# Patch embedding of a vision tower: every group in two halves, half image slots given back early, fourth columns on three engines, third channel in 32 rows

## The edit

All 16 units are halves of a group (256 patches), and the ring has eight places of half the width instead of four. SyncE loads half a slot as soon as the copies of the unit that was in it are done. The fourth columns of pieces 0, 2 and 6 are copied by ScalarE, of 1, 3 and 5 by GpSimd, of piece 4 by VectorE. The third channel is loaded into 32 partitions, four rows ahead of the patch included (their weights are zero), and the zero fill of rows 0 to 3 is gone. GpSimd issues the load of the expert weights after its copies of unit 3, and zeroes the Toeplitz blocks after the copies of the last unit instead of those of the last group but one.

```diff
-RING = 4
+RING = 8
 HT = GT // 2
-UNITS = [(g, a, b) for g in range(NG) for a, b in (((0, HT), (HT, GT)) if g in (0, NG - 1) else ((0, GT),))]
+UNITS = [(g, a, a + HT) for g in range(NG) for a in (0, HT)]
...
-        ring = sb("ring", [P, RING, PQ, GT])
+        ring = sb("ring", [P, RING, PQ, HT])
...
-                for c in range(C):
-                    rows = to[LOW:P // 4] if c == C - 1 else to[P // 4 + c:TOP:2]
-                    eng.dma_start(rows, x_src[g * GI + i, c]).then_inc(images_loaded[g % 2][half], 16)
+                for c in range(C - 1):
+                    eng.dma_start(to[P // 4 + c:TOP:2], x_src[g * GI + i, c]).then_inc(images_loaded[g % 2][half], 16)
+                low = bass.AP(x.tensor, offset=x.offset + (((g * GI + i) * C + C - 1) * IMG - LOW) * IMG,
+                              ap=[[IMG, P // 4], [PATCH * IMG, NP], [1, IMG]])
+                eng.dma_start(to[0:P // 4], low).then_inc(images_loaded[g % 2][half], 16)
...
-        def by_vector_too(p):
-
-            return p in (2, 5)
+        EXTRAS = "ACT", "POOL", "ACT", "POOL", "DVE", "POOL", "ACT"
...
-        def wait_for_copies(eng, g):
-
-            copied = units_until(g) * NPC
+        def wait_for_copies(eng, m):
+
+            copied = (m + 1) * NPC
             eng.wait_ge(mains_ready, copied)
-            eng.wait_ge(extras_by_scalar, extras_before(copied, False))
-            eng.wait_ge(extras_by_vector, extras_before(copied, True))
+            for by in ("ACT", "DVE", "POOL"):
+                eng.wait_ge(extras_ready[by], extras_before(copied, by))
...
-                if g < 2:
-                    eng.wait_ge(gap_zeroed[g][half], 1)
...
             for g in range(2, NG):
-                wait_for_copies(sp, g - 2)
                 for half in range(2):
+                    wait_for_copies(sp, 2 * (g - 2) + half)
                     load_images(sp, g, half)
...
-            zero_gap(pool, 0, 1)
-            pool.wait_ge(patch_weights_turned, NCK)
-            for half in range(2):
-                zero_gap(pool, 1, half)
-
+            def pool_extras(m):
+                g, t0, t1 = UNITS[m]
+                wait_for_images(pool, g, t0, t1)
+                for p in range(NPC):
+                    n = m * NPC + p
+                    if EXTRAS[p] == "POOL":
+                        if n >= RING:
+                            pool.wait_ge(pieces_used, n - RING + 1)
+                        extra(pool.tensor_copy, n, g, t0, t1, p, extras_by_gpsimd)
+
+            pool.wait_ge(rings_zeroed, 1 + RING)
+            for m in range(4):
+                pool_extras(m)
...
-            pool.wait_ge(rings_zeroed, 1 + RING)
-            wait_for_copies(pool, NG - 2)
+            for m in range(4, len(UNITS)):
+                pool_extras(m)
+            wait_for_copies(pool, len(UNITS) - 1)
...
-                    if by_vector_too(p):
+                    if EXTRAS[p] != "ACT":
                         continue
...
-                if g == NG - 2:
+                if (g, t1) == (NG - 2, GT):
                     expert_weights_high_parts()
...
-            zero_gap(dve, 0, 0)
...
-                    if by_vector_too(p):
+                    if EXTRAS[p] == "DVE":
                         extra(dve.tensor_copy, n, g, t0, t1, p, extras_by_vector)
...
-                    if by_vector_too(p):
-                        pe.wait_ge(extras_by_vector, extras_before(n + 1, True))
-                    else:
-                        pe.wait_ge(extras_by_scalar, extras_before(n + 1, False))
+                    pe.wait_ge(extras_ready[EXTRAS[p]], extras_before(n + 1, EXTRAS[p]))
```

More of the change, by code:

```diff
@@ L202, in build @@
         rings_zeroed = sem("rings_zeroed")
-        gap_zeroed = [[sem(f"gap_zeroed_{slot}_{half}") for half in range(2)] for slot in range(2)]
         prepared_by_vector = sem("prepared_by_vector")
@@ L215, in build @@
         extras_by_vector = sem("extras_by_vector")
+        extras_by_gpsimd = sem("extras_by_gpsimd")
         pieces_used = sem("pieces_used")
@@ L297, in build @@
         T_LOADED = 2 * LOADS * 16
-        def zero_gap(eng, slot, half):
-            eng.memset(x_raw[0:LOW, slot, half * XG // 2:(half + 1) * XG // 2], 0.0).then_inc(gap_zeroed[slot][half], 1)
         x_chunk = x_raw.rearrange("p s (t j) -> p s t j", j=PATCH)
@@ L341, in extra, with extras_before @@
             ins.then_inc(ready, 1)
-        def extras_before(n, vector):
-            v = sum(by_vector_too(m % NPC) for m in range(n))
-            return v if vector else n - v
+        extras_ready = {"ACT": extras_by_scalar, "DVE": extras_by_vector, "POOL": extras_by_gpsimd}
+        def extras_before(n, by):
+            return sum(EXTRAS[m % NPC] == by for m in range(n))
         h_b = h[:, 0:NG * GT].rearrange("p (n t) -> p n t", t=GT)
```

## The program it belongs to

```python
patches = X.reshape(B, C, N_PATCHES, PATCH, N_PATCHES, PATCH)
patches = patches.transpose(0, 2, 4, 1, 3, 5).reshape(B, N_PATCHES * N_PATCHES, IN_D)   # IN_D = 3*28*28
tokens = jnp.einsum('bpi,hi->bph', patches, W) + b
tokens = jnp.concatenate([cls, tokens], axis=1)
h = tokens * pos_embed[None, :, :]
h = h + attn(layernorm(h))     # after the patch embedding
h = h + ffn(layernorm(h))      # after that
```

## The kernel as it stood

| | before |
|---|---|
| time, median of 2 runs | 497.52 us (495.16 to 499.89) |
| the profiled execution: its time, its span | 495.8 us, 494.0 us |
| TensorE busy | 396.1 us (80%) |
| VectorE busy | 377.2 us (76%) |
| ScalarE busy | 285.5 us (58%) |
| GpSimd busy | 161.8 us (33%) |
| DMA, mean rate over the span | 109 GB/s |
| the matmuls of the patch embedding, line 1534 | 157.9 us busy, 23.8 us idle just before them |
| chain that ended last: image loads, line 269 | 26% of the span |

### Profiler output for the unedited kernel

The page is one execution under the profiler, slowest core; times in us unless marked ns, Lnnn a source line. Parts: engine busy times, 40 slices in busy tenths (PEclk is TensorE's granted clock), DMA queues, the critical chain, the costliest instruction groups (busy, mean ns, idle before and its releaser), DMA issues.

```text
span 494.0 us, 5448 instructions
## 1 busy us (share of the span) xinstructions
PE 396.1 (80%) x1665; PEld 270.4 (55%) x1673; DVE 377.2 (76%) x734; ACT 285.5 (58%) x501; POOL 161.8 (33%) x187
## 2 busy tenths in 40 slices
PE   1569698997999799868657698890889899888993
PEld 1448443433444347646434498890667667666762
DVE  6699759685792989579767432379999899999996
ACT  1537879896993999598898500031455443444321
POOL 9960000000000052112421000049255467656756
PEclk9869998998999899977776599995699899999997
DMA  7999699889799963840000058910000000000001
GB/s 248 253 267 258 192 238 235 233 232 243 214 211 240 235 197 151 124 53 1 0 1 1 0 74 100 138 32 4 1 0 2 21 20 3 22 23 21 3 21 46
DMA packets 77731, 53.79 MB, mean 109 GB/s; under 512 B 29126, under 2 KB 76966, under 8 KB 77478
## 3 DMA queue, kind: packets, MB, share of 16 engines
q1 hardware_dynamic: 76422, 51.86, 44.0%
q0 software_dynamic: 336, 1.07, 0.7%
q10 hardware_dynamic: 944, 0.53, 0.3%
HBM read 51.11 MB, written 5.47 MB: 115 GB/s over the span
## 4 chain that ended last, share of the span: by engine, by line
SPq 28%; DVE 27%; PE 18%; ACT 12%; issue 9%; DMA 5%; POOL 1%; DVEq 0%; POOLq 0%; ACTq 0%
SPq L269 26%; DVE arena L853 9%; PE ps L1627 6%; ACT arena L1244 5%; ACT ring L1196 4%; PE ps L1534 3%; DMA arena<-in_x_dram 3%; PE ps L1019 2%; DVE arena L1426 2%; DMA arena<-toeplitz_copies 2%; PE ps L1021 2%; PE ps L1020 2%; SPq L290 2%; DVE arena L815 1%; DVE arena L734 1%
## 5 line engine op out<-in xcount | busy, mean ns | idle before, releaser
L1534 PE MATMUL ps<-ring,w_patch 128*128 128x512 f32 (+1 forms) x420 | 157.9, 537 | 23.8 <-ACT ring L1196 13.7
L1196 ACT ACTIVATE ring<-arena 32x512 f32<-32x512 f32 (+1 forms) x150 | 146.7, 978 | 33.7 <-issue 17.9
L1534 PEld LDWEIGHTS ps<-ring,w_patch 128*128 128x128 f32 x420 | 83.9, 203 | 97.2 <-issue 84.5
L1367 DVE COPY ring<-arena 88x1536 f32<-88x1536 f32 (+1 forms) x70 | 91.0, 1384 | 36.1 <-DMA arena<-in_x_dram 27.6
L853 DVE COPY_PREDICATED arena<-arena,ps 128x512 f32<-128x512 int32 x99 | 72.1, 734 | 7.7 <-ACT arena L683 0.7
L1019 PE MATMUL ps<-w_hi,ring_hi 128*128 128x512 f32 x132 | 59.4, 450 | 7.4 <-DVE arena L853 7.3
L1133 POOL MEMSET arena<- 64x1024 f32 x8 | 9.7, 1250 | 145.3 <-ACT ring L1196 145.2
L683 ACT ACTIVATE arena<-ps,arena 128x128 f32<-128x128 f32 x132 | 37.5, 365 | 29.1 <-PE ps L1021 28.7
L1021 PE MATMUL ps<-w_hi,ring_lo 128*128 128x512 f32 x132 | 53.4, 404 | 0.0
L1020 PE MATMUL ps<-w_lo,ring_hi 128*128 128x512 f32 x132 | 53.3, 404 | 0.0
L1244 ACT ACTIVATE arena<-ps,stat 64x192 f32<-64x192 f32 x80 | 47.8, 597 | 7.9 <-DVE stat L1413 7.2
(11 more groups left out here) (175 smaller groups left out, 540.7 us busy)
## 6 DMA issues: line engine op xcount, KB each, us to landing
arena<-in_x_dram SPq DMA_DIRECT2D x192, 196.0 KB
arena<-toeplitz_copies SPq DMA_DIRECT2D x48, 128.0 KB, 4.1
toeplitz_copies<-toeplitz_rows SPq DMA_DIRECT2D x1, 3072.0 KB
out_dram<-h SPq DMA_DIRECT2D x14, 128.0 KB, 2.4
arena<-in_L_tok_W_dram SPq DMA_DIRECT2D x1, 1176.0 KB, 5.4
arena<-in_L_ffn_expert_w_dram POOLq DMA_DIRECT2D x1, 1024.0 KB, 10.2
con<-in_constants_dram SPq DMA_DIRECT2D x1, 297.5 KB, 6.4
h<-in_L_attn_W_proj_dram ACTq DMA_DIRECT2D x1, 256.0 KB, 6.6
```

The costliest lines, as they stand in the source:

```text
L1196: return act.activation(to, src, ACT.Copy)
L1367: dve.tensor_copy(ring_columns(n, t1 - t0), main_columns(g, t0, t1, p)).then_inc(mains_ready, 1)
L1534: ins = pe.matmul(ps[:, (g + 1) % 2, t0:t1], w_patch[:, p, q], ring[:, n % RING, q, 0:t1 - t0], start=(p == 0 and q == 0), stop=(p == NPC ...
```

## On the chip

New time over old: 1.0163, so slower.

The changed kernel took 504.63 us (median of 11 runs, 499.54 to 512.05), the kernel before 498.48 us (median of 10 runs, 491.44 to 502.07). The ratio is 1.0163, with a 95% interval of 1.0107 to 1.022: slower by 1.6%, where 487.5 us was forecast. The profiled execution took 507.07 us, its span is 505.3 us.

A forecast was written before the change was run, and what follows sets the result against it. Patch embedding bound closely by TensorE's matmuls, ScalarE's narrow copies and image loads; 13.7 us of waits and some 2 us at the start gained, less 3 for halves and 3 for rows and zeroing: about 10 off, 487.5 us (479 to 498).

The forecast's parts named there:

- the four extra rows of the third channel: Patch embedding's loads: a third of the bytes grows by a seventh, eating most of 10.9 us; 3 us with the later zeroing.
- The 13.7 us of TensorE's waits for ScalarE: Patch embedding: TensorE idles 13.7 us for ScalarE's narrow copies; with most of these moved off ScalarE, all of it should go.
- The 10.9 us for which SyncE held loads back: Patch embedding: loads held 10.9 us for ScalarE's copies, won back but mostly eaten by extra rows; not added to 13.7 us.
- The 2 us at the start, with the zero fill gone,: Start of the patch embedding: some 2 us should go along with the zero fill.
- Halves on TensorE, 3 us: Patch embedding's matmuls: halves cost TensorE more per column, 126 us at most for six formerly whole groups; taken as 3 us lost.
- The zeroing after the last copies: End of the patch embedding: Toeplitz blocks zeroed after the last copies; 3 us lost, together with the four extra rows.
- GpSimd's copies: Patch embedding: nine copies per 256 patches, estimated at 6.7 us from a 0.74 us two-operand operation, below TensorE's 10.8 us.
- the 1.3 us at which they would have set the pace: Rival, patch embedding: GpSimd's copies take 1.3 us or more, 12 us a unit, kernel near 515 us; slower by over 2%: 0.13.
- the 0.93 us that I took: Patch embedding: each of VectorE's seven wide copies per 256 patches takes 0.93 us; with three narrow ones 9.0 us.

## Review

### Why the prediction was wrong

- **The step that failed: the four extra rows of the third channel.** I had counted only their bytes, let these eat most of the 10.9 us that the loads were to win back, and put 3 us for them and the later zeroing of the Toeplitz blocks together. Loading the third channel into 32 partitions is the main cause of the measured outcome. With that channel put back to 28 partitions from the third group on, and all else as changed, the kernel took 496.77 us instead of 504.63; with the 32 partitions alone put into the kernel before, that one took 506.27 us instead of 497.2. So the form costs some 8 to 9 us by these medians, in either kernel (1.9% and 1.5% by ratios). Run alone, loads of 28 partitions moved 248 GB/s in the mean and of 32 partitions 227, so an image takes 2.78 us instead of 2.43, three times what its bytes explain. Why the wider form is slower than its bytes no run showed; the trace shows only that each of the 64 transfers leaves two more small packets, 128 in all.
- **The 13.7 us of TensorE's waits for ScalarE, taken as won.** They went, down to 0.5 us, but the waits for VectorE's copies grew from 9.9 to 19.3 us and 8.3 us for GpSimd's came, and these engines waited for image loads. The trace of before named the engine that came last; behind it stood, for a good part, the loads, for which VectorE too was idle 27.6 us. With the 32 partitions alone put into the kernel before, the same wait for ScalarE grew to 35.0 us, its copies untouched; with most of the third channel left out of the loads it fell to 9.6 us and the kernel before ran 1.5% faster. A wait that is removed at one engine is given back when the stage's supply comes no sooner.
- **The 10.9 us for which SyncE held loads back, to be won back by giving half slots back early.** The hold did shrink, to 5.8 us, and the DMA engines' share rose from 0.90 to 1.02, yet they moved 225 GB/s instead of 231, and 234 in the changed kernel without copies on GpSimd, with 4.8% more to bring in. Before the change the queue drained its backlog while SyncE waited: in the longest hold, with nothing issued from 130.38 to 134.22 us, the DMA engines stood idle for only some 2 us; and loads of 28 partitions run alone without any pause kept them no more than 0.95 to 0.98 busy. Time in which no transfer is issued is not time in which none runs.
- **The 2 us at the start, with the zero fill gone,** were too few: the first group's matmuls ended at 47.18 us instead of 53.41. In the kernel before three narrow copies of VectorE beside the fill had taken 7.39 us, and 1.18 us after it. The lead of 6.2 us was lost in the rest of the stage.
- **The rest of the change** (halves, eight places, half slots given back, fourth columns on GpSimd, no zero fill, later zeroing) nets to nothing: with 28 partitions the ratio to the kernel before is 0.997, interval 0.9925 to 1.0014. What took the lead of the start back there is not shown; copies beside the loads are one candidate, since loads alone ran at 234 GB/s in the mean beside them and at 248 without.
- **Halves on TensorE, 3 us**, came out: its busy time in these matmuls went from 157.9 to 161.0 us. It was a pick between nothing and an upper bound that was added up wrongly: 504 records at 0.257 us are 129.5 us, not 126.
- **The zeroing after the last copies** held the first group's low part back by 3.1 us, the whole of what I had set aside for both.
- **GpSimd's copies** took 1.02 us, not 0.74, still under the 1.3 us at which they would have set the pace. They also stretched VectorE's wide copies, from 0.81 us in the run without them to 1.09 us, beyond the 0.93 us that I took. With the loads slow neither showed in the time: without any copies on GpSimd the kernel took 504.25 us. They seem to matter once loads are cheap: with most of the third channel left out, VectorE is busy 97% of the stage's middle.

### What to carry to other kernels

Before counting an engine's wait as a gain, follow it one step further back: what do that engine's own operations wait for, and is the DMA already 0.9 busy? If it is, price every byte and every change of a transfer's shape first, by running the transfers alone in both shapes, since their rate may change with the shape, and look at how fast they are issued. A program of a few hundred transfers in alternating phases can settle this in one run, where times of the whole kernel scatter by 2%.

### What the runs showed of the hardware that was not expected

- A transfer of 32 partitions beside two of 28 brought the rate of the same stream from 248 to 227 GB/s, although no transfer got smaller.
- Copies on GpSimd slow VectorE's copies from SBUF to SBUF: 88x768 from 0.81 to 1.09 us, 32x256 from 0.40 to 0.68 us (25.4 / 64 without GpSimd, 21.7 / 32 with it). The Trainium skill, "SBUF — State Buffer", section "SBUF: two separate sides", says that GpSimd and VectorE's two-port operations take turns on a shared pair of ports, held for a whole instruction. The trace agrees in direction: VectorE's copies of both sizes lengthen when GpSimd copies too, and three 32x256 copies took 7.39 us beside GpSimd's zero fill against 1.18 us after it. Whether these copies ran in that mode no run shows.
